# Layer 1 edge pass of a four-layer graph network: bias addition on VectorE, and a longer lag of the sync engine's stores and copies

### What is the reference?

```python
Bx = x @ WB + bB
Cx = x @ WC + bC
Ax = x @ WA + bA
m = Bx[row] + Cx[col] + (edge_attr @ WE + bE)
m = jax.nn.sigmoid(m) * Ax[row]
agg = jax.ops.segment_sum(m, col, num_segments=x.shape[0])
return jax.nn.relu(agg + (x @ Wres + bres))
...
x = _layernorm(x + _L1_gnn_ref(...), axis=-1)
```

### What was edited?

Four things change, all in the edge pass of layer 1. The product that adds the row of biases bB + bC + bE to the sigmoid's argument is gone; the VectorE addition that read the second half of the products (+ bA) now reads both halves and adds a row of 256 biases. The order of the two that read PSUM turns round: ScalarE's sigmoid reads the sum in SBUF behind VectorE's addition, one step later, and VectorE's final product comes one step later too. The sync engine stores lone nodes 10 half steps behind their load, not 6, and copies the target rows to DRAM 3 steps behind, not 2. The lone nodes' output has 10 buffers, not 5.

```diff
--- before.py
+++ after.py
@@ -556,8 +556,8 @@
             xsT, xdT = sb(c2, "xsT", [128, ER, G, P]), sb(c2, "xdT", [128, ER, G, P])
             if l != 3:
                 ws, wd = sb(c2, "ws", [D, cols]), sb(c2, "wd", [D, D])
-                brow = sb(c2, "brow", [128, cols if l == 2 else D])
-            t1, t2 = sb(c2, "t1", [P, ER, G, D]), sb(c2, "t2", [P, ER, G, D])
+                brow = sb(c2, "brow", [128, cols if l else D])
+            t1, t2 = sb(c2, "t1", [P, ER, G, D]), sb(c2, "t2", [P, ER, G, 2 * D if l == 1 else D])
             ps_s = self.ps(c2, pre + "ps_s", [128, G, 128])
             ps_d = ps_s if l == 0 else self.ps(c2, pre + "ps_d", [128, G, 128])
             ps_h = [self.ps(c2, pre + f"ps_h{k}", [128, 512]) for k in range(2 if l < 2 else 4)]
@@ -591,7 +591,6 @@
                 ps_e = self.ps(c2, pre + "ps_e", [128, G, 128])
                 got_e = [sem(pre + f"got_e{k}") for k in range(ER)]
                 tr_e, ev_e, raised = sem(pre + "tr_e"), sem(pre + "ev_e"), sem(pre + "raised")
-                bA = sb(c2, "bA", [P, D])
                 lone = LoneNodes1(self, c2, pre + "lone_")
             if l != 2:
                 spooled = [sem(pre + f"spooled{k}") for k in range(XR)]
@@ -643,7 +642,7 @@
                       (self.bcol[:], a["L0_gnn_b_out"].rearrange("(d a) -> d a", a=1)),
                       (lone.beta[:], rows_of(a["L0_gnn_beta"], P)), (lone.bcol[:], a["L0_gnn_beta"].rearrange("(d a) -> d a", a=1))]
             if l == 1:
-                W += [(we[:], a["L1_gnn_WE"]), (bA[:], rows_of(a["L1_gnn_bA"], P))]
+                W += [(we[:], a["L1_gnn_WE"]), (brow[:, D:2 * D], rows_of(a["L1_gnn_bA"], 128))]
                 W += [(lone.w[:], a["L1_gnn_Wres"]), (lone.bias[:], rows_of(a["L1_gnn_bres"], 1))]
                 W += [(b3[:, k, :], rows_of(a["L1_gnn_b" + n], 128)) for k, n in enumerate("BCE")]
             if l == 2:
@@ -675,8 +674,8 @@
                             st.freed(sp, tr_e, ER)
                             load_rows(sp, ea[:, st.slot(ER)], ea_v[:, bass.ds(first(st), G), :], got_e[st.slot(ER)])
 
-                        beside = [(2, [(0, lambda st: lone.load(sp, st)), (6, lambda st: lone.store(sp, st))])]
-                        keep_xd = (2, lambda st: spool(sp, st))
+                        beside = [(2, [(0, lambda st: lone.load(sp, st)), (10, lambda st: lone.store(sp, st))])]
+                        keep_xd = (3, lambda st: spool(sp, st))
                         moved = sp.value_load(self.flag[0:1, 0:1], min_val=0, max_val=N_EDGES)
                         with sp.If(moved > 0):
                             pipeline(sp, ESTEPS, EU, [*stages, (0, lambda st: load(st, ordered)), keep_xd], beside)
@@ -773,7 +772,6 @@
                                 i = mm(o[:, D:2 * D], dst_t, wd[:], start=False, stop=True, **kw)
                             if l == 1:
                                 mm(o[:, 0:2 * D], src_t, ws[:], start=True, stop=False, **kw)
-                                mm(o[:, 0:D], self.e0[:], brow[:], start=False, stop=False, **kw)
                                 mm(o[:, 0:D], dst_t, wd[:], start=False, stop=False, **kw)
                                 i = mm(o[:, 0:D], eaT[:, slot, k, :], we[:], start=False, stop=True, **kw)
                             if l == 2:
@@ -819,12 +817,12 @@
                             st.freed(act, scored, ER, 3)
                         for k, m, h in units(st):
                             tiles = bass.ds(first(st) + k, m)
-                            act.wait_ge(prod, st.j * per + k // m + 1)
+                            act.wait_ge(raised if l == 1 else prod, st.j * per + k // m + 1)
                             if l == 0:
                                 A.activation(keep[:, tiles, :], h[:, :, 0:D], ACT.Copy)
                                 i = A.activation(t1[:, slot, k:k + m, :], h[:, :, D:2 * D], ACT.Copy)
                             if l == 1:
-                                i = A.activation(t1[:, slot, k:k + m, :], h[:, :, 0:D], ACT.Sigmoid)
+                                i = A.activation(t1[:, slot, k:k + m, :], t2[:, slot, k:k + m, 0:D], ACT.Sigmoid)
                             if l == 2:
                                 A.activation(keep[:, tiles, :], h[:, :, D:2 * D], ACT.Copy)
                                 i = A.activation(t1[:, slot, k:k + m, :], h[:, :, 2 * D:3 * D], ACT.Copy)
@@ -844,7 +842,7 @@
                     if l == 0:
                         pipeline(act, ESTEPS, EU, [(0, evac), (2, use)], beside)
                     else:
-                        pipeline(act, ESTEPS, EU, [(0, evac), (1, use)], beside)
+                        pipeline(act, ESTEPS, EU, [(0, evac), (2 if l == 1 else 1, use)], beside)
 
                 @block.vector
                 def _(dve):
@@ -920,14 +918,14 @@
                         slot = st.slot(ER)
                         st.freed(dve, vec_done, ER, nv)
                         for k, m, h in units(st):
-                            dve.wait_ge(act_done, st.j * per + k // m + 1)
-                            V.tensor_tensor(t2[:, slot, k:k + m, :], h[:, :, D:2 * D], over_tiles(bA[:], m), ALU.add).then_inc(raised, 1)
+                            dve.wait_ge(prod, st.j * per + k // m + 1)
+                            V.tensor_tensor(t2[:, slot, k:k + m, :], h, over_tiles(brow[0:P], m), ALU.add).then_inc(raised, 1)
 
                     def use1(st):
                         slot = st.slot(ER)
                         for k, m, h in units(st):
-                            dve.wait_ge(raised, st.j * per + k // m + 1)
-                            V.tensor_tensor(keep[:, bass.ds(first(st) + k, m), :], t2[:, slot, k:k + m, :], t1[:, slot, k:k + m, :],
+                            dve.wait_ge(act_done, st.j * per + k // m + 1)
+                            V.tensor_tensor(keep[:, bass.ds(first(st) + k, m), :], t2[:, slot, k:k + m, D:2 * D], t1[:, slot, k:k + m, :],
                                             ALU.mult).then_inc(vec_done, 1)
 
                     def use2(st):
@@ -986,7 +984,7 @@
                     stages = [(0, lambda st: gather_columns(st) if st.has(XR) else None)]
                     stages += [(1, spread_rows)] * spread
                     if l != 0:
-                        stages += [(3, raise1)] * (l == 1) + [(2, evac), (3, (use0, use1, use2, use3)[l])]
+                        stages += [(3, raise1)] * (l == 1) + [(2, evac), (4 if l == 1 else 3, (use0, use1, use2, use3)[l])]
                     if l == 3:
                         stages[-1:] = [(3, leaky), stages[-1], (3, mask)]
                     if l != 1:
@@ -2368,6 +2366,8 @@
 class LoneNodes1(LoneNodes):
 
 
+    ON = 10
+
     def __init__(self, b, ctx, pre):
         LoneNodes.__init__(self, b, ctx, pre, 1)
         self.x_read = self.held
```

### What does the profiler show before the change?

The page is one execution under the profiler, slowest core; times in us unless marked ns, Lnnn a source line. Parts: engine busy times, 40 slices in busy tenths (PEclk is TensorE's granted clock), DMA queues, the critical chain, the costliest instruction groups (busy, mean ns, idle before and its releaser), DMA issues. The chain is left out here.

```text
span 5022.3 us, 89312 instructions
## 1 busy us (share of the span) xinstructions
PE 3703.1 (74%) x18970; PEld 2722.4 (54%) x18970; DVE 3313.0 (66%) x13964; ACT 2634.2 (52%) x7429; POOL 3237.4 (64%) x2636
## 2 busy tenths in 40 slices
PE   5777748848999966468820059999995899884997
PEld 4666636637777754246610047777774566652443
DVE  5777777745555566446664359899896455658875
ACT  4776746745766654312200028888886566661222
POOL 6888815764333337766637758888884777751655
PEclk9998879978888887689965579999998888886998
DMA  5666624535555555422201132333321455541332
GB/s 139 184 184 183 180 87 130 148 84 156 158 160 150 148 159 160 117 68 70 69 15 31 31 84 83 87 86 86 86 78 55 126 153 150 147 136 41 97 87 66
DMA packets 400316, 559.84 MB, mean 111 GB/s; under 512 B 167560, under 2 KB 184155, under 8 KB 399866
## 3 DMA queue, kind: packets, MB, share of 16 engines
q1 hardware_dynamic: 236702, 439.21, 29.8%
q0 software_dynamic: 161040, 115.30, 10.1%
q10 hardware_dynamic: 2124, 0.98, 0.1%
HBM read 285.65 MB, written 283.18 MB: 113 GB/s over the span
## 5 line engine op out<-in xcount | busy, mean ns | idle before, releaser
L713 POOL DMA_INDIRECT e_xs<-x_after,e_ixs x600 | 729.4, 1216 | 620.7 <-DVE e_ixs L492 420.9
L502 POOL DMA_INDIRECT x_after<-m_u_o,m_pcols x400 | 478.4, 1196 | 337.0 <-issue 330.3
L502 POOL DMA_INDIRECT out_x<-m_u_o,m_pcols x200 | 239.7, 1198 | 274.1 <-issue 180.4
L1871 PE MATMUL n_ps_v<-n_w,n_hid 128*125 128x128 f32 x3200 | 377.5, 277 | 13.8 <-DVE n_v L1970 9.9
L1871 PEld LDWEIGHTS n_ps_v<-n_w,n_hid 128*125 128x125 f32 x3200 | 358.5, 188 | 31.0 <-DVE n_v L1970 11.3
L1897 ACT ACTIVATE n_hid<-n_ps_f,n_b 128x500 f32<-128x500 f32 x400 | 271.0, 678 | 176.6 <-PE n_ps_f L1864 173.7
L1864 PE MATMUL n_ps_f<-n_hT,n_w 128*128 128x500 f32 x800 | 352.4, 583 | 0.0
L807 ACT COPY e_xsT<-e_ps_s 128x500 f32<-128x500 f32 x200 | 113.1, 566 | 409.3 <-PE e_ps_s L742 380.1
L2117 ACT ACTIVATE e_lone_o<-e_lone_o,e_lone_lnnb,e_lone_lnrs 125x128 f32<-125x128 f32 x800 | 326.4, 480 | 0.0
L502 POOL DMA_INDIRECT agg<-m_ro,m_pcols x200 | 241.3, 1206 | 125.8 <-DVE m_pcols L492 65.8
L713 POOL DMA_INDIRECT e_xs<-in_x,e_ixs x200 | 249.7, 1248 | 65.8 <-issue 58.9
(11 more groups left out here) (414 smaller groups left out, 11804.6 us busy)
## 6 DMA issues: line engine op xcount, KB each, us to landing
e_lone_x<-x_after SPq DMA_DIRECT2D x200, 224.0 KB
xd_rows<-e_xd SPq DMA_DIRECT2D x150, 224.0 KB
m_x<-xd_rows SPq DMA_DIRECT2D x150, 224.0 KB
e_lone_x<-in_x SPq DMA_DIRECT2D x100, 224.0 KB
agg<-e_zero SPq DMA_DIRECT2D x50, 448.0 KB
x_after<-e_lone_x SPq DMA_DIRECT2D x100, 224.0 KB
sums<-m_ro SPq DMA_DIRECT2D x100, 224.0 KB
y_rows<-m_u_o SPq DMA_DIRECT2D x100, 224.0 KB
```

Of the source, the lines that this page charges most:

```text
L502: self.nc.gpsimd.indirect_dma_start(dst, bass.IndirectOffsetOnAxis(cols[:, slot, k:k + 1], 0), ro[:, slot, k, :], None, bounds_check=N_NOD ...
L713: nc.gpsimd.indirect_dma_start(rows[:, slot, k, :], None, x_in, bass.IndirectOffsetOnAxis(ix[:, slot, k:k + 1], 0)).then_inc(got[slot], 16)
L1871: i = nc.tensor.matmul(ps_v[0:P, k, :], hid[:, st.slot(2), f, k, :], w2[:, f, :], start=(f == 0), stop=(f == F - 1), skip_group_check=True)
```

### How fast was the old version?

| | us |
|---|---|
| median of 3 runs | 5033.05 (5024.27 to 5036.46) |
| profiled execution, own time | 5024.14 |
| its span | 5022.3 |
| TensorE matmul busy in the span | 3703.1 (74%) |
| VectorE busy | 3313.0 (66%) |
| ScalarE busy | 2634.2 (52%) |
| GpSimd busy | 3237.4 (64%) |

### Faster or slower?

Run time went down by 2.5%.

The kernel after takes 4,900.49 us (median of 4 runs, 4,892.72 to 4,911.12) beside 5,028.66 us before on the same chip (5,022.76 to 5,036.46): a ratio of 0.9746, 95% interval 0.9721 to 0.977, 128 us faster. The profiled execution is the slowest of the four (4,911.12 us, span 4,909.0).

A forecast was written before the change was run, and what follows sets the result against it. The prediction took TensorE's own work to bound the edge pass of layer 1. Its terms, 78 for the bias products + 12 for loading ahead - 20 for ScalarE's waits and transfers, gave 70 us saved: 4,963 us, between 4,925 and 5,000.

The forecast's parts named there:

- TensorE's own work bounds this pass: Edge pass of layer 1: TensorE busy 120 of each 130 us, so what leaves it shortens the pass.
- 400 products, 77.8 us, all of it reaches the end: TensorE, edge pass: removing 400 bias products of 277 ns saves 77.8 us, none with idle time ahead.
- 27 us more on VectorE, none at the end: VectorE's addition widens from 256 to 512 elements: about 27 us more, absorbed by over 50 us idle in each 130.
- Up to 15 us back from loading ahead: Sync engine loads ahead with later stores: up to 15 us of TensorE's 48.4 us waiting returns; 12 in the sum.
- 20 us set against it: Edge pass: about 20 us lost as ScalarE's ordered waits and transfers show, with TensorE at about 10.5 us a step.
- The rival path in the prediction: VectorE's 2.7 us row waits hold addition and sigmoid in 50 steps: 135 us against 78, about 5,090; slower 0.05.

### Why the prediction fell short: right way, half the size

The prediction gave 4,963 us, between 4,925 and 5,000, with 0.88 for faster. The kernel took 4,900.49 us where the one before took 5,028.66: faster, by 128 us instead of 70.

**The main cause.** In the kernel before, TensorE's own work did not set the pace of this pass. At full clock a step of its work takes 11.21 us with the product that the change removes and 10.34 us without, but the pass took 13.16 us a step. A closed ring through the sync engine held it there: load of the rows to be spread, VectorE's work on them and on a lone group (500 nodes taken as without edges) up to its statistics, ScalarE's scaling, the store of a lone group, and behind that store, in the same in-order list, the next load of rows. The ring made VectorE late, TensorE paused for it, and behind the longer pauses TensorE ran at half clock, which lengthened the steps further. The change puts the store two steps further back and opens the ring. Then the pass takes 10.59 us a step. Of the 128 us, about 43 are the removed product's own work; the other 85 are pauses and half clock that went.

Neither half of the change does it alone. With the later stores and copies alone the kernel took 4,977.77 us, 47 faster than before. With the product removed and the stores left at 6 half steps it took 5,034.39, no faster at all. With both, 4,900.49. Loading the rows a step ahead with the stores still close behind their loads gave 4,938.17, 96 us faster than with the stores alone put back: most of what the early stores cost goes when the ring is opened and they stay early.

**"TensorE's own work bounds this pass": wrong, and the step that failed.** It was read from a busy time of 120 in 130 us. But TensorE ran at 0.88 to 0.89 of its clock there: in about every second step it paused for VectorE's late sum for longer than its usual 0.45 us, and after a pause of 1.85 us, for one, its next 8 products took 2.07 us where they take 1.14 at full clock. Half clock fills idle time with busy time. The proof is the kernel with the product removed and the stores at 6: 400 matmuls less to do, and TensorE was still busy 598.2 us of its pass against 605.8, at 0.83 of its clock. The Trainium skill, in "Perfetto Trace Analysis", section Identifying the Most-Contended Engine, says that matmul busy share is a poor measure of how close one is to the limit. It gives pipelining as its reason; the runs here agree with the advice and show another reason, the clock.

**"400 products, 77.8 us, all of it reaches the end": right in size, by luck, and on one condition.** With the later stores in place, keeping the product cost 74.8 us (4,975.33 against 4,900.49). But the 77.8 us are the busy time of its line, which overlaps with the next: 0.38 us a pair, where the next pair starts after 0.22. Its own work is 0.87 us a step, 43 us; the rest of the 74.8 came with half clock, which the run that kept the product shows behind a 0.45 us pause in 15 of 49 steps and the kernel after in none. With the stores as they were, removing the product was worth 3.4 us (5,037.79 against 5,034.39), which is within the spread.

**"27 us more on VectorE, none at the end": right for the kernel after.** The addition went from 418 to 685 ns, 26.6 us in 100. With later stores and the product kept, the new order took 4,975.33 us and the old one 4,977.77. With the stores as before, the new order alone cost 13 us (5,037.79 against 5,024.57); the addition lies on the ring there, which is the likely reason and not shown by itself.

**"Up to 15 us back from loading ahead" (12 in the sum): the mis-sized term.** The later stores, with the later copies, gave 47 us alone (with only the copies' lag put back the new kernel took 4,906.24 us, a difference within the spread). The estimate counted only TensorE's 48.4 us of waiting in the rows. It left out what the clock adds behind a pause (in the pass with the lags alone TensorE lost 26.1 us of idle and 26.7 us of busy time), and above all it didn't follow the two long waits that it quoted, 309.6 us of the sync engine and 122.8 us of VectorE, to see that they are links of one ring. The Trainium skill, in "DMA: Bandwidth & Descriptors", section Anatomy of one DMA — SWDGE (gpsimd) path, says of the GpSimd path that any wait on a semaphore happens on the issuing sequencer, before dispatch. The trace of the kernel before agrees for the sync engine: the store stood until ScalarE ended at 1421.5 us, and the load that waits for nothing on ScalarE was issued behind it, at 1423.57.

**"20 us set against it" for ScalarE's waits and the transfers: not seen.** The transfers rose from 152 to 189 GB/s over the pass, and VectorE's waits for rows fell to 9.3 us. The lags (47 us) and the product (75) measured apart come to 122 of the 128 us, which leaves nothing to take off. Of the 58 us by which the sum fell short, 35 lie in the term for loading ahead and 20 in this one.

**The rival path in the prediction** had VectorE's waits for the rows hold up the sigmoid as well: 135 us against the 78 saved, 57 us slower, 5,090 us. The waits are gone with the later stores. Where the stores were left at 6 and the product removed, the kernel was 10 us slower than before (5,034.39 against 5,024.57) and not 57.

What stays open: what decides whether half clock follows TensorE's usual pause of 0.45 us. It did so in 13 of the first steps of the run with rows a step ahead, which account for its 38 us distance to the new kernel, in 15 or 16 steps each with the lags alone, with the product kept and with the stores put back, and in none of the kernel before and the kernel after. So it also stays open how the loss with the stores put back divides between the ring and the clock.

### What carries over to other kernels?

Before a pass is called bound by TensorE, look at its granted clock: at 0.88 with long pauses in every second step, busy time is partly what a slower ring leaves room for. Price a matmul by the distance from its start to the next start, and a step by the fastest one in the trace, not by the busy time of a line. Where an engine that issues loads and stores in order waits long behind a store, write down several steps from load to load; if the chain closes in one step, the lag of that store is the thing to change first: here a saving elsewhere counted for nothing until then. Price two parts of a change together, since each can be worth nothing alone.

### What did the runs show of the hardware?

A pause of TensorE of 0.45 us in each step was followed by half clock (8 products in 2.07 us) in 13 steps, up to about 1,330 us, of the run with rows a step ahead, 13.6 us a step, and by full clock (1.14 us) in most steps later in the same run and of the kernel after, 10.3 us a step. The granted clock was 0.73 in the one 50 us stretch and 1.00 in the other, for the same code and the same pause. In the kernel before half clock came with or behind 23 of 24 longer pauses (0.57 to 3.35 us) and behind none of 23 pauses of 0.45 us.

Two lines of matmuls on TensorE overlap in the trace: a pair that is busy for 0.38 us is followed by the next pair after 0.22 us, so 77.8 us of a line's busy time were 43 us of the pass at full clock.
